# Scaling the hidden state by columns with a broadcast beta instead of by rows before the transposes

**Profiler page.** How to read it: one execution, slowest core, us unless ns; L and a number is a source line. 1 busy time by engine, 2 the same in 40 slices (tenths; PEclk the granted TensorE clock), 3 DMA queues, 4 the chain that set the end, 5 groups by cost and what they waited for, 6 DMA issues and landing times.

```text
span 388.2 us, 6719 instructions
## 1 busy us (share of the span) xinstructions
PE 373.8 (96%) x1853; PEld 271.2 (70%) x1853; DVE 277.9 (72%) x603; ACT 240.3 (62%) x361; POOL 215.3 (55%) x283
## 2 busy tenths in 40 slices
PE   1999999999999999999999999999999999999995
PEld 1664577777777777777777777777777777777763
DVE  4667367686968777786968677786869677777843
ACT  2425375766767666766667576757667676665733
POOL 5755858476573747475674747385655747130500
PEclk9999999999999999999999999999999999999998
DMA  8794445546545655555555556555465456554676
GB/s 216 234 354 101 82 143 205 203 178 215 217 158 215 229 226 224 182 209 202 210 182 216 186 226 230 216 193 214 176 225 213 162 210 233 216 216 162 273 288 258
DMA packets 28673, 80.52 MB, mean 207 GB/s; under 512 B 7064, under 2 KB 8360, under 8 KB 28656
## 3 DMA queue, kind: packets, MB, share of 16 engines
q1 hardware_dynamic: 23936, 75.81, 50.3%
q0 software_dynamic: 4096, 4.20, 6.1%
q10 hardware_dynamic: 624, 0.30, 0.4%
HBM read 12.13 MB, written 67.12 MB: 204 GB/s over the span
## 4 chain that ended last, share of the span: by engine, by line
PE 95%; DMA 2%; DVE 1%; ACT 1%; ACTq 0%; issue 0%
PE o_ps L1142 48%; PE conv_ps L1233 15%; PE conv_ps L1239 8%; PE o_ps L1170 7%; PE o_ps L1069 4%; PE sum_ps L1207 2%; PE sum_ps L1219 2%; PE mix_ps L1219 2%; PE et_ps L1197 2%; PE sum_ps L1183 2%; DMA b_col<-in_b 2%; PE o_ps L1113 1%; PE o_ps L1080 1%; PE sum_ps L1075 0%; PE et_ps L1188 0%; DVE hT L824 0%
## 5 line engine op out<-in xcount | busy, mean ns | idle before, releaser
L427 POOL DMA_INDIRECT gathered<-in_wte,idx_now x128 | 128.9, 1007 | 44.1 <-issue 34.3
L538 ACT ACTIVATE obuf<-o_ps,mean_sb,a_sb 128x512 f32<-128x512 f32 x128 | 99.8, 779 | 74.9 <-PE o_ps L1170 47.8
L743 DVE TENSOR_SCALAR obuf<-o_ps,a_sb,mean_sb 128x512 f32<-128x512 f32 x128 | 102.4, 809 | 52.5 <-PE o_ps L1142 27.6
L1142 PE MATMUL o_ps<-w_hi,u_hi 128*128 128x512 f32 x256 | 89.8, 432 | 0.0
L1142 PE MATMUL o_ps<-w_lo,u_hi 128*128 128x512 f32 x256 | 80.5, 395 | 0.0
L1142 PE MATMUL o_ps<-w_hi,u_lo 128*128 128x512 f32 x256 | 80.4, 395 | 0.0
L1233 PE MATMUL conv_ps<-et_hl,shift_hi 128*128 128x512 f32 x256 | 65.5, 398 | 0.8 <-DVE hT L824 0.8
L1233 PEld LDWEIGHTS conv_ps<-et_hl,shift_hi 128*128 128x128 f32 x256 | 48.0, 188 | 13.5 <-DVE hT L824 1.6
L1142 PEld LDWEIGHTS o_ps<-w_hi,u_lo 128*128 128x128 f32 x256 | 48.0, 187 | 11.7
L1142 PEld LDWEIGHTS o_ps<-w_lo,u_hi 128*128 128x128 f32 x256 | 48.1, 188 | 11.2
L1142 PEld LDWEIGHTS o_ps<-w_hi,u_hi 128*128 128x128 f32 x256 | 39.8, 189 | 16.7 <-issue 12.4
(11 more groups left out here) (132 smaller groups left out, 425.0 us busy)
## 6 DMA issues: line engine op xcount, KB each, us to landing
out<-obuf SPq DMA_DIRECT2D x127, 512.0 KB, 2.9
h_all<-in_wT SPq DMA_DIRECT2D x4, 1024.0 KB, 6.7
gathered<-in_wte,idx_now POOLq DMA_INDIRECT x128, 3.1
aT_sb<-in_aT SPq DMA_DIRECT2D x1, 1024.0 KB, 10.6
bfT_sb<-in_bfT SPq DMA_DIRECT2D x1, 1024.0 KB, 12.4
lagged<-xbar_twice SPq DMA_DIRECT2D x1, 672.5 KB, 3.9
obuf<-in_w SPq DMA_DIRECT2D x2, 256.0 KB, 7.4
out<-obuf SPq DMA_DIRECT2D x2, 256.0 KB
```

The lines of the kernel that those rows point to most:

```text
L427: pool.indirect_dma_start(gathered[p][:, i, :], None, wte, bass.IndirectOffsetOnAxis(ap=idx_now[p][:, i:i + 1].bitcast(U32), axis=0),).the ...
L538: nc.scalar.activation(obuf[:, q, i % 2, 0:512], o_ps[:, 2 * (i % 2), :], ACT.Identity, bias=mean_sb[pc][:, i:i + 1], scale=a_sb[pc][:, i: ...
L743: nc.vector.tensor_scalar(obuf[:, q, i % 2, 512:L], o_ps[:, 2 * (i % 2) + 1, :], a_sb[pc][:, i:i + 1], mean_sb[pc][:, i:i + 1], ALU.mult, ...
L1142: last = mm(o_ps[:, 2 * (i % 2) + n, :], lhsT, rhs[:, 512 * n:512 * (n + 1)], start=(i % 2 == 0 and f == 0), stop=(i % 2 == 1 and f == len ...
```

**Starting point.**

| | before |
|---|---|
| time, median of 3 | 390.15 us |
| profiled execution | 390.34 us, span 388.2 us |
| granted TensorE clock, mean | 0.996 |
| PE busy (matmul) | 373.8 us, 96% of the span |
| VectorE busy | 277.9 us, 72% |
| ScalarE busy | 240.3 us, 62% |
| GpSimd busy | 215.3 us, 55% |
| hardware DMA queue q1, share of 16 engines | 50.3% |
| chain that ended last | PE 95%, DMA 2%, DVE 1%, ACT 1% |
| eviction of half a tile: ScalarE, VectorE | 779 ns, 809 ns mean |
| even tile 0 starts in two steps that follow each other | 201.32 and 222.92 us |

**Task.**

```python
h = _L0_tok_ref(x, ...)                      # tanh(embeddings of 16 shifts @ w1 + b1) @ w2 + b2
h = h + _L0_attn_ref(_layernorm(h, axis=-1)) # autocorrelation over the 1024 features
h = h + _L0_ffn_ref(_layernorm(h, axis=-1), W, bias, A, Bf, coeffs, scales)
```

**Change tried.** In the 14 steps in which all three stages run (in the code `mid and front`, without step 1; `by_rows`), the rows are no longer scaled and turned. After the third group of rank-one terms TensorE turns `beta` (128x8 to 8x128), VectorE copies it to SBUF, SyncE stores its 1,024 numbers (4 KB) in DRAM and, once they are there, loads them back to 128 partitions: half the tokens to partitions 0 to 63, the other half to 64 to 127 (2 KB a partition, 256 KB in all). VectorE multiplies `hT` by that in two instructions of 64x512, ScalarE copies the product into `u_hi`, and VectorE takes the difference. ScalarE's copy waits for both products, and VectorE's difference for the whole copy. The places in each engine's order of work stay. The steps at either end keep the old way.

```diff
             def step(g, u, front, mid, back):          # SyncE
+                by_rows = mid and front and not in_step(1, g, u)
...
                         for i in range(2):
+                            if by_rows and q == 2 and i == 0:
+                                wait_alone(sp, beta_T_kept, b, sp_passed)
...
+                                sp.dma_start(beta_line.rearrange("(i p) -> i p", p=P), beta_T[:, :]).then_inc(beta_stored, 16)
+                            if by_rows and q == 2 and i == 1:
+                                wait_alone(sp, beta_stored, 16 * b, sp_passed)
...
+                                for half in range(2):
+                                    sp.dma_start(beta_all[E * half:E * (half + 1), :],
+                                                 beta_line[HALF * half:HALF * (half + 1)].unsqueeze(0).to_broadcast([E, HALF])).then_inc(beta_in, 16)
                             sp.wait_ge(oa_kept, NT * c + 2 * q + i + 1)
                             sp.wait_ge(ov_kept, NT * c + 2 * q + i + 1)
                             sp.dma_start(out_tiles[bass.ds(NT * c + 2 * q + i, 1)].rearrange("a p o -> (a p) o"),
...
-                if mid:                                # ScalarE, after keep_odd(1), before take_tanh(1)
-                    act.wait_ge(ut_done, b + 1)
+                if mid and front and not in_step(1, g, u):
+                    act.wait_ge(bh_T_ready, 2 * b)
+                    nc.scalar.copy(u_hi[pb][E:P, :], bh_T[E:P, :]).then_inc(hi_kept, 2)
+                    act.wait_ge(xt_done, b + 1)
+                    nc.scalar.copy(xT[pb][:, :], et_ps[:, 0:P]).then_inc(xt_kept, 1)
...
+                def keep_beta_T():                     # VectorE, after add_shifts(0)
+                    dve.wait_ge(beta_turned, b)
+                    nc.vector.tensor_copy(beta_T[:, :], et_ps[0:NT, P:2 * P]).then_inc(beta_T_kept, 1)
+
+                def scale_h_T():
+                    dve.wait_ge(beta_in, 32 * b)
+                    for hh in range(2):
+                        nc.vector.tensor_tensor(bh_T[E:P, HALF * hh:HALF * (hh + 1)], hT[pb][E * hh:E * (hh + 1), 0:HALF],
+                                                beta_all[E * hh:E * (hh + 1), :], ALU.mult).then_inc(bh_T_ready, 1)
...
                     add_shifts(1)                      # VectorE
-                if mid:
+                if by_rows:
+                    scale_h_T()
+                    dve.wait_ge(hi_kept, 2 * b + 2)
+                    nc.vector.tensor_tensor(u_lo[pb][E:P, :], bh_T[E:P, :], u_hi[pb][E:P, :].bitcast(F32),
+                                            ALU.subtract).then_inc(lo_kept, 2)
...
+                def transpose_beta():                  # TensorE
+                    pe.wait_ge(scal_step, 7 * b + 7)
+                    pe.wait_ge(et_lo_kept, 2 * a + 2)
+                    tr(et_ps[0:NT, P:2 * P], beta[:, :], ident_sb[:, :]).then_inc(beta_turned, 1)
...
                 if back:
                     even_tile(2)
                     four_rank_terms(2)
+                if by_rows:
+                    transpose_beta()
+                if back:
                     odd_tile(2)
```

More of the change, by code:

```diff
@@ L84, in tower_kernel @@
         xbar_twice = nc.dram_tensor("xbar_twice", (2 * L,), F32, kind="Internal").ap()
+        beta_line = nc.dram_tensor("beta_line", (T,), F32, kind="Internal").ap()
         ids_sb = sb("ids_sb", [P, NSEQ * NT], I32)
@@ L143, in tower_kernel @@
         minus_half = sb("minus_half", [P, NT])
+        beta_T = sb("beta_T", [NT, P])
+        beta_all = sb("beta_all", [P, HALF])
+        bh_T = sb("bh_T", [P, T])
         obuf = sb("obuf", [P, 4, 2, L])
@@ L271, in tower_kernel @@
         u_ready = sem("u_ready")
+        beta_turned = sem("beta_turned")
+        beta_T_kept = sem("beta_T_kept")
+        beta_stored = sem("beta_stored")
+        beta_in = sem("beta_in")
+        bh_T_ready = sem("bh_T_ready")
         x_step = sem("x_step")
@@ L371, in step @@
             def step(g, u, front, mid, back):
+                b = 2 * g + u - 1
+                by_rows = mid and front and not in_step(1, g, u)
                 if back:
@@ L377, in step @@
                         for i in range(2):
+                            if by_rows and q == 2 and i == 0:
+                                wait_alone(sp, beta_T_kept, b, sp_passed)
+                                if not isinstance(b, int) or b > 1:
+                                    wait_alone(sp, beta_in, 32 * (b - 1), sp_passed)
+                                sp.dma_start(beta_line.rearrange("(i p) -> i p", p=P), beta_T[:, :]).then_inc(beta_stored, 16)
+                            if by_rows and q == 2 and i == 1:
+                                wait_alone(sp, beta_stored, 16 * b, sp_passed)
+                                if not isinstance(b, int) or b > 1:
+                                    wait_alone(sp, bh_T_ready, 2 * (b - 1), sp_passed)
+                                for half in range(2):
+                                    sp.dma_start(beta_all[E * half:E * (half + 1), :],
+                                                 beta_line[HALF * half:HALF * (half + 1)].unsqueeze(0).to_broadcast([E, HALF])).then_inc(beta_in, 16)
                             sp.wait_ge(oa_kept, NT * c + 2 * q + i + 1)
@@ L629, in step @@
                     keep_odd(1)
-                if mid:
-                    act.wait_ge(ut_done, b + 1)
+                if mid and front and not in_step(1, g, u):
[3 more added lines that the diff above has]
+                    nc.scalar.copy(xT[pb][:, :], et_ps[:, 0:P]).then_inc(xt_kept, 1)
+                elif mid:
+                    act.wait_ge(ut_done, 1 if in_step(1, g, u) else 2)
                     for odd_tiles in range(2):
@@ L846, in twice @@
                     return in_strips(col).unsqueeze(4).to_broadcast([P, 2, 2, NT // 2, 2])
+                by_rows = mid and front and not in_step(1, g, u)
+                def keep_beta_T():
[6 more added lines that the diff above has]
+                                                beta_all[E * hh:E * (hh + 1), :], ALU.mult).then_inc(bh_T_ready, 1)
                 def scale_h():
                     dve.wait_ge(scal_step, 7 * b + 7)
-                    nc.vector.tensor_tensor(bh_row, h_row[:, :, 0:E],
-                                            beta[:, :].unsqueeze(2).to_broadcast([P, NT, E]), ALU.mult).then_inc(u_ready, 1)
+                    if not by_rows:
+                        nc.vector.tensor_tensor(bh_row, h_row[:, :, 0:E],
+                                                beta[:, :].unsqueeze(2).to_broadcast([P, NT, E]), ALU.mult).then_inc(u_ready, 1)
                     nc.vector.reciprocal(inv_a[:, :], a_sb[pb][:, :]).then_inc(x_step, 1)
@@ L924, in step @@
                     nc.vector.memset(extra[:, 2:4, :].bitcast(F32), 0.0).then_inc(extra_zeroed, 1)
+                if by_rows:
+                    keep_beta_T()
                 if back:
@@ L1177, in odd_tile @@
                     main_products(2 * q + 1).then_inc(o_done, 1)
-                def transpose_scaled():
[L1181 to L1185, removed]
+                by_rows = mid and front and not in_step(1, g, u)
+                def transpose_beta():
+                    pe.wait_ge(scal_step, 7 * b + 7)
+                    pe.wait_ge(et_lo_kept, 2 * a + 2)
+                    tr(et_ps[0:NT, P:2 * P], beta[:, :], ident_sb[:, :]).then_inc(beta_turned, 1)
+                def transpose_scaled():
+                    if not by_rows:
+                        pe.wait_ge(u_ready, 1 if in_step(1, g, u) else 2)
+                        for j in range(NT // 2):
+                            last = tr(sum_ps[:, P * j:P * (j + 1)], bh_row[:, 2 * j:2 * j + 2, :].rearrange("p i e -> p (i e)"),
+                                      ident_sb[:, :])
+                        last.then_inc(ut_done, 1)
                     pe.wait_ge(x_ready, b + 1)
@@ L1195, in transpose_rows @@
                     ge(pe, xt_kept, a - 1)
+                    ge(pe, beta_T_kept, b - 1)
                     for j in range(NT // 2):
```

**Estimate beforehand.** TensorE was taken to bound the kernel; a later even tile 0 (2.4 us) plus 0.4 us, mostly the DRAM trip, gave 2.8 us in 14 steps, 390 + 39 = 429 us, range 412 to 445 us.

**Effect.** New time over old: 1.182, so slower.

The changed kernel takes 461.84 us (median of 4 runs, 459.32 to 464.60), against 390.29 us for the kernel before, timed beside it: a ratio of 1.182, with a 95% interval of 1.178 to 1.186. It is slower by 71.6 us, or 5.1 us in each of the 14 changed steps. The forecast was 429 us, with a range up to 445 us.

A forecast was written before the change was run, and what follows sets the result against it.

The forecast's parts named there:

- The direction: Whole kernel: slower by over 0.2%, chance 0.94; within 0.2% 0.02, faster by over 0.2% 0.04.
- the mechanism of the wait: End of each changed step: tile 6's eviction stands behind the high and low copies, so even tile 0 starts 2.4 us later.
- Its durations: After VectorE's add: two products of 0.70, copy 1.05, difference about 1.35, eviction 0.81, 0.2 us between them.
- The forecast term: Next step's even tile 0 starts some 2.4 us later in every step, from the queue behind VectorE's add.
- The DRAM trip: Beta's store and load end at 220.5 to 221.5 us, adding 0 to 1 us a step, likely 0.5.
- the sum: 2.4 us plus 0.4 (mostly the trip) is 2.8 us in 14 steps, 39 us on top of 390.
- The forecast saving: TensorE's chain: four transposes (0.44 us) removed, one for beta added (about 0.11, perhaps 0.3), saving 0.1 to 0.3 us a step.
- The strongest counter-case: Copies and difference take about half, trip hidden, tile 6's eviction not delayed: 386 us; faster by over 0.2% had chance 0.04.

**Why the prediction was wrong.**

**The direction and the mechanism of the wait were right.** The prediction said that TensorE's saving would be lost because the eviction of tile 6, for which the next step's first tile waits, stands behind the copies, and that the new products stand behind VectorE's add in that queue. Its durations held: 4.8 us were forecast from the add's end to the next tile (two products 1.40, copy 1.05, difference 1.35, eviction 0.81, 0.2 between them). Without the trip 4.84 us were measured from the start of the products (1.40, 1.04, 1.22 and 0.8 us, the rest between them). With the store and load of beta taken out (a constant tile in their place) the kernel took 424.2 us, 33.4 us over the kernel before, which is 2.4 us for each of 14 steps. The forecast term was 2.4 us. With the products moved ahead of the add as well, it took 395.0 us.

**The DRAM trip was in its bounds, above its likeliest value.** The forecast was 0 to 1 us of wait a step, likely 0.5, and the sum had 0.4. VectorE waited 0.93 us, so this term was 0.5 us a step or 7 us too small. The store was quicker than priced (the load, which waits for it, was issued 1.5 us after it, 226.47 to 227.94 us, where 2 to 2.9 us was forecast). The load was slower: a median of 3.8 us from issue to landing, where 2.9 us was taken from a lone 256 KB row, which in the kernel is a copy inside SBUF and no load from DRAM. It is issued behind the 512 KB store of an output tile; that this store slows it was not tested. For transfers issued by GpSimd the Trainium skill, "DMA: Bandwidth & Descriptors", section "Anatomy of one DMA — SWDGE (gpsimd) path", gives about 2.0 us plus the size over 436 GB/s; an estimate worked out from that is 2.3 us for 128 KB. These loads are issued by SyncE, and the trace's 3.8 us decides.

**The step that failed is the sum, which had no term for TensorE's clock.** It counted waits alone, 2.8 us in 14 steps, and so took TensorE's matmuls to last as long as before. But in or behind most of the stalls, 3.6 us on average, the granted clock fell to half, 1.2 GHz, for 75 us in all, and the pair of matmuls that took 0.63 us took 1.06 us. With 14 unused matmuls added in each stall the clock stayed at 0.998 and the time fell from 461.8 to 437.3 us. These 24.6 us are the part that pushed the time out of the range: 437.3 us lies in it. The forecast of 429 us, with 7 us more for the trip and 25 us for the clock, gives 461 us. The Trainium skill, "TensorE: Matmul & The Clock Gate", section "What's actually happening", says that a hardware block sets the clock by how busy TensorE has been recently. The trace agrees: the clock fell in or behind 13 of 14 stalls and stayed up when they were filled. One stall of 3.70 us left it at 1.00.

**The main cause of the measured outcome** is that tile 6's eviction comes late in the order of ScalarE and VectorE: in the step shown the tile was ready at 232.0 us and its evictions started at 236.1 and 236.4 us. So TensorE stands still for 3.6 us in 13 of the 14 steps (1.9 us in the last) and then mostly runs slow for some us. The 71.6 us divide, each part by a run:

| part | us | from |
|---|---|---|
| half clock in and behind the stalls | 24.6 | 461.8 to 437.3, stall filled |
| the wait for the DRAM trip | 13.1 | 437.3 to 424.2, trip taken out |
| products late in the queue | 29.2 | 424.2 to 395.0, products moved ahead of the add |
| what is left with early products | 4.3 | 395.0 to 390.8; TensorE's 14 waits for `x_row` there are 4.2 us |

The parts were taken off in this order; in another order the clock's part would be spread over the others. They add up to about 71.1 us; the 0.5 us to 71.6 is the difference of the two medians of before, 390.3 and 390.8.

**The saving was real on TensorE and never showed in the time.** Four transposes that took 0.44 us together gave way to one of 0.22 us. The forecast saving of 0.1 to 0.3 us a step holds by that. But the kernel before had no slack at this place: TensorE already waited 0.2 us there for tile 6's eviction, so arriving 0.2 us earlier only makes that wait longer. With no trip and early products the kernel was still 1.0% slower than before (0.6 to 1.4%), there by the waits for `x_row`. The strongest counter-case, 386 us, needed the copies and the difference to take half the forecast durations; they took 1.04 and 1.22 us, where 1.05 and 1.35 us were forecast.

**What to carry to other kernels.**

When work is taken off the busiest engine, ask what the other engines' queues hold ahead of the instruction that releases it next: here two engines delivered just in time, and products placed behind a late add cost 2.1 us a step, where the removed transposes had saved 0.2 us. An eviction whose tile is ready belongs ahead of work that still waits for something; moving it there gave back 32 us with the transfers untouched. Price a new stall of TensorE with the clock behind it: of the 5.1 us that a step lost here, 1.8 us were that.

**What the runs showed of the hardware.**

The half clock was not proportional to the stall. In the changed kernel, with 13 stalls of 3.06 to 3.80 us before even tile 0, the mean granted clock was 0.919. It fell with the shortest of these and not with one of 3.70 us. With 13 stalls of 2.56 to 2.58 us (the trip taken out) the mean was 0.993 and the clock fell behind one of them. With twelve stalls of 2.05 to 2.22 us and a shorter one behind each (tile 6 evicted first) it was 0.985, and the clock fell behind two of the twelve and behind the stall of 3.23 us in the last changed step. So no length of stall in these runs separates the ones that cost clock from the ones that don't. Taking 0.9 us a step of waiting away therefore gave 2.7 us a step (461.84 to 424.19 us in 14 steps). And adding 196 matmuls, 3.42 us for the 14 of a step, made the kernel 24.6 us faster, because they ran in time in which TensorE would have stood idle and the clock stayed up.
